# Pacing GpSimd's indirect transfers in a two-stage expert network with attention between

**Profiler page.** The page is one execution under the profiler, slowest core; times in us unless marked ns, Lnnn a source line. Parts: engine busy times, 40 slices in busy tenths (PEclk is TensorE's granted clock), DMA queues, the critical chain, the costliest instruction groups (busy, mean ns, idle before and its releaser), DMA issues.

```text
span 446.8 us, 11683 instructions
## 1 busy us (share of the span) xinstructions
PE 395.7 (89%) x3605; PEld 279.4 (63%) x3606; DVE 349.4 (78%) x1302; ACT 286.7 (64%) x589; POOL 247.2 (55%) x348
## 2 busy tenths in 40 slices
PE   7989999999898857888888889976899799999974
PEld 7735487877676644556465556654477678778633
DVE  5887578888959886878897898877688878878864
ACT  1395687755676753787777778765756467676630
POOL 8686554436451146374757666477626748555530
PEclk9996999999999955999999999999999899999997
DMA  7920114554444411000000101010221222211036
GB/s 226 320 102 14 35 48 142 183 175 154 133 127 135 151 37 35 21 8 20 25 13 25 27 20 31 26 31 31 61 57 42 72 55 59 59 53 48 31 122 190
DMA packets 25860, 35.15 MB, mean 79 GB/s; under 512 B 4281, under 2 KB 18545, under 8 KB 24658
## 3 DMA queue, kind: packets, MB, share of 16 engines
q1 hardware_dynamic: 20866, 24.62, 16.7%
q0 software_dynamic: 4944, 9.90, 8.0%
HBM read 15.45 MB, written 18.24 MB: 75 GB/s over the span
## 4 chain that ended last, share of the span: by engine, by line
PE 59%; DVE 19%; issue 6%; ACT 6%; POOL 5%; DMA 2%; DVEq 1%; SPq 0%; POOLq 0%; ACTq 0%
PE bank L973 13%; PE bank L992 12%; PE bank L982 6%; DVE mx L2135 4%; PE bank L1182 3%; PE bank L2496 2%; DMA early<-y_scratch 2%; PE bank L1901 2%; ACT early L1713 2%; PE bank L1177 2%; PE bank L962 2%; PE bank L1919 2%; POOL orr L1659 1%; PE bank L1853 1%; PE bank L2002 1%
## 5 line engine op out<-in xcount | busy, mean ns | idle before, releaser
L992 PEld LDWEIGHTS bank<-w2c,hT 128*128 128x128 f32 x624 | 76.5, 194 | 23.6 <-issue 22.7
L992 PE MATMUL bank<-w2c,hT 128*128 x624 | 78.0, 279 | 4.8 <-ACT hT L761 4.8
L973 PE MATMUL bank<-w1s,xT 128*128 x156 | 74.2, 597 | 1.0 <-DVE w2c L2370 0.6
L2135 DVE TENSOR_REDUCE mx<-bank 128x4 f32<-128x1024 f32 (+1 forms) x48 | 58.5, 1220 | 13.8 <-PE bank L1862 13.4
L1713 ACT ACTIVATE early<-bank 128x768 f32<-128x768 f32 x64 | 51.8, 813 | 23.7 <-PE bank L1909 23.0
L1378 DVE BATCH_NORM_STATS2 st<-wide 128x6 f32<-128x512 f32 x78 | 50.1, 683 | 20.1 <-ACT wide L755 19.9
L761 ACT COPY hT<-bank 128x1024 f32<-128x1024 f32 (+1 forms) x40 | 39.5, 989 | 33.2 <-PE bank L982 33.2
L514 POOL DMA_INDIRECT xgw<-xn_scratch,slot_u x39 | 37.4, 960 | 35.5 <-PE bank L962 24.3
L483 POOL DMA_INDIRECT y_scratch<-yo,dest_u x39 | 38.9, 997 | 30.7 <-PE bank L982 11.9
L580 POOL DMA_INDIRECT yk<-y_scratch,posi x32 | 32.2, 1007 | 42.4 <-DMA y_scratch<-yo 17.6
L755 ACT ACTIVATE wide<-bank 128x1024 f32<-128x1024 f32 (+1 forms) x40 | 40.1, 1002 | 12.0 <-PE bank L973 11.4
(11 more groups left out here) (380 smaller groups left out, 895.6 us busy)
## 6 DMA issues: line engine op xcount, KB each, us to landing
xr_scratch<-row_buf SPq DMA_DIRECT2D x8, 1032.0 KB
xgw<-xr_scratch SPq DMA_DIRECT2D x39, 64.5 KB, 1.8
y_scratch<-yo SPq DMA_DIRECT2D x19, 128.0 KB, 1.8
w1s<-in_L_ffn_W_dram SPq DMA_DIRECT2D x1, 2048.0 KB, 8.9
early<-y_scratch SPq DMA_DIRECT2D x8, 256.0 KB, 3.6
xn_scratch<-row_buf SPq DMA_DIRECT2D x1, 1024.0 KB
out_dram<-xs SPq DMA_DIRECT2D x8, 128.0 KB, 2.8
row_buf<-row_buf SPq DMA_DIRECT2D x6, 128.0 KB
```

The lines of the kernel that those rows point to most:

```text
L973: last = pe.matmul(bank[h_at[u] + j][:], xT[:, u, j, :], w1s[:, bass.ds(e * FF, FF)], start=True, stop=True)
L992: last = pe.matmul(o[:, j * DIM:(j + 1) * DIM], hT[:, u, j, c * P:(c + 1) * P], w2c[:, bass.ds(e * (FC * DIM) + c * DIM, DIM)], start=(c = ...
L2135: dve.tensor_reduce(mx[:, c:c + 2 * per].rearrange("p (a q) -> p q a", q=2), quad[:, low:low + 2, :].rearrange("p q (a e) -> p q a e", a=p ...
```

**Old kernel.**

| | before |
|---|---|
| median of 3 runs | 448.87 us |
| the profiled execution's own time | 448.83 us |
| its span | 446.8 us |
| TensorE busy | 395.7 us (89%) |
| VectorE busy | 349.4 us (78%) |
| ScalarE busy | 286.7 us (64%) |
| GpSimd busy | 247.2 us (55%) |
| mean granted TensorE clock | 0.96 |

**Task.**

```python
def ffn(x):                                   # used twice
    logits = xt @ Wr + br;  p = softmax(logits)
    probs, idx = top_k(p, 2);  probs /= probs.sum(-1)
    h = layernorm(relu(xt @ W1[e] + b1[e])) * g1[e] + be1[e]      # e in 8 experts
    y = layernorm(relu(h @ W2[e] + b2[e])) * g2[e] + be2[e]
    return sum over the two experts of gate * y
x = x + 0.5 * ffn(layernorm(x))
x = x + attention(layernorm(x))               # 8 heads, causal, difference of two softmaxes
x = x + 0.5 * ffn(layernorm(x))               # x: 8 x 256 x 128, D = 128, F = 512
```

**Modification.** GpSimd's program gets waits on TensorE's steps ahead of its fetches and stores, and some of its work changes places. In the first loop's last pairs the fetches of token rows go one for each pair in place of two together. Behind the loop the eight fetches for batches 2 and 3 are held to score groups, and `root(2)` stands ahead of the fetches for batch 3. In turn 2 the fetches for batch 4 are held to later groups. The attention's pieces beside the first loop stand up to one step later. The large stores of empty rows go out after each of pairs 1 to 9 in place of every second pair. At the seam `outgoing(0)` is held until the fourth `turn_h`, the last scatter stands ahead of the destination numbers, the first pairs' stores are paced too, and `hidden(6)` stands ahead of `turn_x(7)`.

```diff
-                    if p % 2 == 1 and p // 2 <= NE:
-                        empty_rows(sp, sems["f2"], p // 2)
+                    if 1 <= p <= NE + 1:
+                        empty_rows(sp, sems["f2"], p - 1)
...
+                pool.wait_ge(S["hTp"], 4)
                 outgoing(0)
                 scatter(pool, S, 14)
+                scatter(pool, S, 15)
                 numbers(4)
-                scatter(pool, S, 15)
                 numbers(5)
                 outgoing(1)
                 for p in range(2, PAIRS):
-                    if p >= 4 and p + 4 < PAIRS:
+                    if p + 4 < PAIRS:
                         numbers(p + 4)
-                    outgoing(p, 4 <= p < PAIRS - 4)
-                    if p < 4:
-                        numbers(p + 4)
+                    outgoing(p, p < PAIRS - 4)
...
+            def gather_apart(p):
+                for j in tiles[p + 4]:
+                    pool.wait_ge(S[("xTp", "h")[j]], p + 3 - j)
+                    gather(2 * p + 8 + j, 2 * (p % 2) + j)
+                pool.wait_ge(S["A"], p + 1)
...
-            gather_rows(pool, 0, (0,))
-            gather_pair(BESIDE + 2)
-            gather_rows(pool, 0, (1,))
-            gather_pair(BESIDE + 3)
+            token_rows(pool, 0, 0, 0)
+            gather_apart(BESIDE + 2)
+            token_rows(pool, 0, 1, 0)
+            gather_apart(BESIDE + 3)
+            pool.wait_ge(S["yld0"], ROWS // 2)
+            token_rows(pool, 0, 0, 1)
+            gather_apart(BESIDE + 4)
+            token_rows(pool, 0, 1, 1)
+            gather_apart(BESIDE + 5)
             root(pool, 0)
...
 between and behind of PE (ACT and DVE in the same way): the step m of each piece
-  turn_norm(0) behind 5, project(0,0) between 6, project(0,1) behind 6
+  turn_norm(0) behind 6, project(0,0) between 7, project(0,1) behind 7
-  k halves behind 8, 9; q halves between 9, 10; turn_norm(1) between 11
+  k halves behind 9, 10; q halves between 10, 11; turn_norm(1) behind 11
 DVE
-  early_combine(0,1), statistics(0) between 4; norm(0) between 5
+  early_combine(0,1), statistics(0) behind 5; norm(0) between 6
-  early_combine(1,1), statistics(1) behind 8; norm(1) between 10
+  early_combine(1,1), statistics(1) behind 10; norm(1) between 11
...
-            gather_rows(pool, 2, (0, 1))
+            pool.wait_ge(S["yld0"], landed(0))
+            token_rows(pool, 2, 4, 0)
+            pool.wait_ge(A["s"], 3)
+            token_rows(pool, 2, 5, 0)
+            pool.wait_ge(A["s"], 4)
+            token_rows(pool, 2, 4, 1)
+            pool.wait_ge(A["s"], 5)
+            token_rows(pool, 2, 5, 1)
             pool.wait_ge(S["xnst"], EMPTIED)
             row_numbers(pool, 1).then_inc(F["base"], 1)
-            gather_rows(pool, 3, (0,))
             root(pool, 2)
-            gather_rows(pool, 3, (1,))
+            pool.wait_ge(S["yld1"], landed(3) - ROWS)
+            token_rows(pool, 3, 6, 0)
+            behind_scores(2, 1)
+            token_rows(pool, 3, 7, 0)
+            behind_scores(2, 2)
+            pool.wait_ge(S["yld1"], landed(3) - ROWS // 2)
+            token_rows(pool, 3, 6, 1)
+            behind_scores(2, 3)
+            token_rows(pool, 3, 7, 1)
...
-                if 2 <= t < BATCH - 2:
+                if 3 <= t < BATCH - 2:
                     behind_scores(t, 0)
                     rows_apart(t, 0, 0)
...
                 if 2 <= t < BATCH - 2:
-                    behind_scores(t, 4)
+                    if t == 2:
+                        behind_scores(t, 4)
+                        rows_apart(t, 0, 0)
+                    behind_scores(t, 5 if t == 2 else 4)
                     rows_apart(t, 0, 1)
-                    behind_scores(t, 5)
+                    behind_scores(t, 6 if t == 2 else 5)
                     rows_apart(t, 1, 0)
...
             turn_h(5, 1)
-            turn_x(7, 3, 1)
             pe.wait_ge(F["eid"], 2)
             e = e + experts(pe, eid, 12, 2)
             hidden(6, 0, e[12:14])
+            turn_x(7, 3, 1)
             second(5, 1, e[10:12])
```

More of the change, by code:

```diff
@@ L541, in moe_gpsimd @@
             pool.wait_ge(S["yst1"], 8 * BESIDE)
-            gather_rows(pool, 0, (0,))
-            gather_pair(BESIDE + 2)
-            gather_rows(pool, 0, (1,))
-            gather_pair(BESIDE + 3)
-            root(pool, 0)
[L547 to L552, removed]
+            token_rows(pool, 0, 0, 0)
[7 more added lines that the diff above has]
+            gather_apart(BESIDE + 5)
+            root(pool, 0)
+            token_rows(pool, 1, 2, 0)
+            gather_apart(BESIDE + 6)
+            token_rows(pool, 1, 3, 0)
+            gather_apart(BESIDE + 7)
+            pool.wait_ge(S["yld1"], ROWS // 2)
+            token_rows(pool, 1, 2, 1)
+            pool.wait_ge(S["A"], BESIDE + 9)
+            token_rows(pool, 1, 3, 1)
             root(pool, 1)
@@ L842, in between @@
             def between(m):
-                if m == 6:
+                if m == 7:
                     projected(act, 0, 0, BESIDE_BANK)
-                if m == 7:
+                if m == 8:
                     piece(act, 0, 0)
-                if m == 9:
+                if m == 10:
                     turned_half(act, qT_of(0), BESIDE_BANK, "q", 0, 0)
-                if m == 10:
+                if m == 11:
                     turned_half(act, qT_of(0), BESIDE_BANK, "q", 0, 1)
-                if m == 11:
-                    turned_norm(act, 1, BESIDE_BANK)
             def behind(m):
@@ L858, in behind @@
                     turned_weights(act, BESIDE_BANK)
-                if m == 5:
+                if m == 6:
                     turned_norm(act, 0, BESIDE_BANK)
-                if m == 6:
+                if m == 7:
                     projected(act, 0, 1, BESIDE_BANK)
                     filled_values(act, 0)
-                if m == 7:
+                if m == 8:
                     piece(act, 0, 1)
-                if m == 8:
+                if m == 9:
                     turned_half(act, kT_of(0), BESIDE_BANK, "k", 0, 0)
-                if m == 9:
+                if m == 10:
                     turned_half(act, kT_of(0), BESIDE_BANK, "k", 0, 1)
+                if m == 11:
+                    turned_norm(act, 1, BESIDE_BANK)
             if first:
@@ L1075, in between, with behind @@
                     turn_weights(pe, BESIDE_BANK)
-                if m == 6:
+                if m == 7:
                     project(pe, 0, 0, BESIDE_BANK)
-                if m == 9:
+                if m == 10:
                     pe.wait_ge(A["kTc"], 1)
                     turn8(pe, q6, 0, BESIDE_BANK).then_inc(A["qTp"], 1)
-                if m == 10:
+                if m == 11:
                     pe.wait_ge(A["kTc"], 2)
                     turn8(pe, q6, 1, BESIDE_BANK).then_inc(A["qTp"], 1)
+            def behind(m):
+                if m == 6:
+                    pe.wait_ge(A["wTc"], 1)
+                    turn_norm(pe, 0, BESIDE_BANK)
+                if m == 7:
+                    pe.wait_ge(A["vc"], 1)
+                    project(pe, 0, 1, BESIDE_BANK)
+                if m == 9:
+                    pe.wait_ge(A["kcopy"], 1)
+                    pe.wait_ge(A["vc"], 2)
+                    turn8(pe, k6, 0, BESIDE_BANK).then_inc(A["kTp"], 1)
+                if m == 10:
+                    pe.wait_ge(A["qTc"], 1)
+                    turn8(pe, k6, 1, BESIDE_BANK).then_inc(A["kTp"], 1)
                 if m == 11:
@@ L1086, in between @@
                     turn_norm(pe, 1, BESIDE_BANK)
[L1088 to L1102, removed]
             def shared_bias(q):
@@ L1472, in behind @@
                     steps["early_combine"](0, 0)
-                if m == 7:
+                if m == 5:
+                    steps["early_combine"](0, 1)
+                    steps["statistics"](0)
+                if m == 8:
                     steps["split"](0, 1)
                     steps["early_combine"](1, 0)
-                if m == 8:
+                if m == 10:
                     steps["early_combine"](1, 1)
```

**Estimate beforehand.** TensorE was taken to pace the first loop's last pairs; behind it, GpSimd's program order delays root(3) and VectorE's maxima on the chain of waits. -1.1 + 0.4 + 1.8 - 0.3 = +0.8 us gave 449.7 us, between 446.6 and 451.6.

**Outcome.** The edit cost 0.78% of the run time.

The changed kernel takes 452.98 us in the median (21 runs, 448.86 to 457.07), against 448.87 us before (21 runs, 445.97 to 452.54). The ratio is 1.0078, with a 95% interval of 1.0053 to 1.0103: slower by 0.8%, about 3.5 us. The chip has a second, slower state that some executions fall into, and ratios are taken without these and against executions of the kernel before made alongside, so a ratio is not the quotient of two medians (these two are 4.1 us apart). The profiled execution took 453.38 us with a span of 450.0 us, against a span of 446.8 us before.

A forecast was written before the change was run, and what follows sets the result against it.

The forecast's parts named there:

- The sum: Whole kernel: -1.1 (first loop) + 0.4 (loop's end) + 1.8 (turn 3) - 0.3 (seam) = +0.8 us, so 449.7 us.
- Late root of batch 3: Behind the loop, GpSimd: root(3) starts near 193 us behind batch 4's four fetches; VectorE used its result at 191.79 before.
- The term for the stretch behind the loop: Behind the first loop: turn 3 slips by about 1.8 us through the late root(3), and nothing later wins it back.
- First loop, -1.1 us and +0.4 us at its end: Last pairs: norm one step later gives back about 1.1 us; norm(1) and last q half before first scores cost 0.4.
- the load of expert numbers: First loop near step 5: taken as the 1.06 us issue gap, exposed when TensorE's queue has run dry.
- Seam, -0.3 us: Seam: gains at most 0.3 us; same fetches needed for pair 6, whose W1 products pass only one short turn.

**Why the prediction was wrong.**

The main cause of the 0.8% is the set of holds on batch 3's fetches behind the first loop. With the pacing behind the loop alone, the kernel was 0.79% slower than before (451.35 us in the median without three outliers, against 447.88 us); with batch 3's fetches (and the root of batch 2 between them) put back and batches 2 and 4 still paced, 448.68 us, 0.17% more with an interval that holds zero; and with the whole pacing behind the loop taken out of the changed kernel, 448.62 us, the time of before. The profiles show how it acts: GpSimd works in program order, so holding batch 3's last fetch pushed batch 3's combination, batch 4's fetches and the root for batch 3 back together.

The prediction forecast 449.7 us, 0.8 us slower, in a range that ended at 451.6. The median was 452.98 us, 3.5 us slower by the ratio. The sum missed in two places: about 1 us of gains in the first loop and at the seam that did not come, and the loss behind the loop, put at 1.8 us and measured at 3.5 us.

- Late root of batch 3: it was to start near 193 us, because four fetches, one wait for landing and a later combination stand ahead of it. It started at 191.17 us in the changed kernel and at 193.71 us with the pacing alone, against 189.52 us before; behind VectorE's statistics, which it reads, it started 2.47 and 2.10 us late, against 0.08 us. The mechanism was right. VectorE's wait for it was 0.80 us and 0.42 us, smaller than the 1.8 us of the sum. That VectorE can't hide such a wait is shown by delaying this root alone: VectorE waited 2.44 us and the kernel took 452.67 us.
- The term for the stretch behind the loop, 1.8 us, was the mis-sized one: 0.79% is 3.5 us. The prediction counted only the late root, and left out a collision. The combination of batch 3, moved 4.5 us back, now runs beside the operations in which VectorE splits batch 2's q and k. In the changed kernel the two subtractions for k and q took 0.68 and 1.08 us against 0.41 and 0.42 us; with the pacing alone the subtractions `hT` and `k` took 1.21 and 0.85 us against 0.68 and 0.41 us where batch 3's fetches were early. That is 0.9 to 1.0 us, more than the wait. The operations for k and q that were stretched ended 0.3 us after GpSimd's (183.46, 184.46 and 187.10 us, against 183.17, 184.19 and 186.81 us), and the larger `hT` 0.54 us after (185.14 against 184.60 us): each needed most of its own 0.41 or 0.68 us once GpSimd was done. The Trainium skill, "SBUF — State Buffer", section "Who interferes with whom", says that a VectorE instruction with two SBUF inputs contends with a GpSimd instruction that reads SBUF, over a port pair that one of them locks for itself; these times agree.
- Wait and collisions together are seen in one stretch, from the start of VectorE's subtraction `hT` of batch 2 to its sums of squares. It takes 12.75 us in all four profiles with neither these holds nor a delayed root (before, only the seam's hold added, batch 3's fetches put back, the whole pacing taken out). With the holds it takes 14.60 us in the changed kernel, 14.56 us in it without the seam's hold, 13.62 us in it with the seam of before, and 13.69 us with the pacing alone. So the holds cost 0.9 to 1.85 us there. For the changed kernel the parts nearly add up: 0.93 us for the two subtractions, 0.22 us for a longer copy of q, 0.80 us of waiting and 0.26 us for a longer `od` (it adds the weighted outputs), less the 0.41 us that VectorE had idle ahead of the maxima before.
- The rest of the 3.5 us, 1.6 us or more, is not in that stretch and was not located. TensorE's clock is at most a part of it. The changed kernel's runs average a granted clock of 0.961, those of the pacing alone 0.960, those of the changed kernel without it 0.968, and those of before 0.963 to 0.964. Over 57 runs of the kernel before, a straight line gives 2.1 us more for a clock 0.01 lower; by this estimate 0.003 is worth some 0.6 us. And among runs with a clock of 0.963 to 0.966 the changed kernel averages 450.5 us (4 runs) and the kernel before 447.5 us (23 runs, made beside the experiments), still 3 us apart. With the root alone delayed the clock averaged 0.955, worth some 1.9 us by the same line, and the stretch grew by 2.34 us: together 4.2 of its 4.7 us. In its profile the clock fell right behind the wait. The Trainium skill, "TensorE: Matmul & The Clock Gate", section "HAM oscillation — how this bites in real kernels", describes a kernel in which the waits for data drop the clock again before each tile; here one wait was followed by one fall, and behind the waits of 0.80 and 0.42 us for the root no fall followed, so that a clock lowered by the late root is not shown for the changed kernel.
- First loop, -1.1 us and +0.4 us at its end: the issue gap of 1.06 us did vanish, but the wait for VectorE ahead of it grew from 0.36 to 0.94 us, and the wait at the loop's end became 1.88 us. TensorE began the score group behind batch 1's projection at 157.39 us instead of 157.42. The step that failed is that a norm one step later is no longer waited for: in this profile it is waited for longer. That the gap came from the load of expert numbers, as the prediction took it, was not tested.
- Seam, -0.3 us: no gain was found. The changed kernel with the seam of before took 452.63 us, with only the hold of pair 0's stores removed 450.72 us, and the kernel before with that hold alone 448.19 us, a ratio of 1.0002. The waits for rows at 358 us that the profile shows are real, 0.41 and 0.37 us, but no effect on the time could be measured.

**What to carry to other kernels.**

A hold put into an in-order engine's stream delays everything behind it: list what stands behind, down to the smallest operation that another engine reads, and not only what is held. Then look at what the displaced operations will run beside: here two-input operations of VectorE lasted longer beside those of GpSimd. Where a profile of a change shows several suspects, run each alone: for the conspicuous waits at the seam no cost could be measured, while a few inconspicuous operations out of place made the result.

**What the runs showed of the hardware.**

A wait of 2.44 us for one small operation came with a loss of 4.7 us (1.06%, interval 0.70 to 1.42%): 2.34 us in the stretch that holds the wait, and a lower average clock over all runs.

In single executions the places where the clock falls in the attention differ, and each fall has a price. Between VectorE's second and third sums of squares behind the loop, the six profiles with a fall between 217 and 225 us take 20.86 to 20.92 us, the three without one 19.45 or 19.46 us. Between the sixth and the seventh, the five with a fall between 300 and 306 us take 18.33 to 18.38 us, the four without 16.77 us. So these falls cost 1.4 and 1.6 us. The changed kernel's profile has both and that of before neither, which is nearly all of the 3.2 us between their spans; the 1.85 us of wait and collisions are hidden by a start of the stretch that was 1.89 us earlier. Both the falls and the early start also occur without the change's holds. With only a wait at the seam added, more than 100 us later, the clock was at half at 217 to 221 us as well, and the stretch started 1.83 us earlier than before. And the version of the changed kernel without the pacing behind the loop has both falls and runs at the time of before. So a fall in one profile is no evidence for a cause, and neither is the difference of two spans: here the medians of kernels that differ in one part gave it.
